# Refilling attention stacks by direct SBUF-to-SBUF transfers instead of through a scratch tensor in HBM

### What is the reference?

```python
x = x + xattn(layernorm(x), ctx, ctx, W_q, W_k, W_v, W_o, q_pos, k_pos, mask)
x = x + ffn(layernorm(x), W_exp, b_exp, up_weights, up_bias, down_weights, W_con, b_con, down_bias)

# xattn
scores = einsum('bhqd,bhkd->bhqk', Q, K) / sqrt(16) - slope[h] * (q_pos - k_pos)
scores = where(mask == 0, -inf, scores)
e = exp(scores - max(scores))
out = einsum('bhqk,bhkd->bhqd', e / (1 + sum(e)), V) @ W_o.T
# ffn
h = gelu(butterfly(x @ W_exp + b_exp) + up_bias)
y = butterfly(h) @ W_con + b_con + down_bias
```

### Which lines change?

The parts of a chunk are laid out plainly and moved from their SBUF buffer into the rows of the stack, 16 rows for each of six terms, without the scratch tensor. A half of a stack is now eight of the 16 heads over all four batches, where it was two batches over all heads, so that a run of one head is 512 tokens (1 KB). Score slots go head half by head half, and maxima and attention outputs are handled in pairs of batches of one head half; maxima go straight from `max_rows` into the stack. The wait of ScalarE before it overwrites a part is now on the stack's transfer instead of on the store.

```diff
-STACK_DMAS = 8
+STACK_DMAS = 14
+TERMS = ((0, 0), (0, 1), (0, 2), (1, 0), (1, 1), (2, 0))
-    part_scr = nc.dram_tensor("part_scr", (2, 2, 2, PARTS, DM, GT // 2), BF16).ap()
-    pos_scr = nc.dram_tensor("pos_scr", (2, 2, PARTS, P, GT // 2), BF16).ap()
-    max_scr = nc.dram_tensor("max_scr", (GB, PARTS * HEADS, P), BF16).ap()
+    pos_scr = nc.dram_tensor("pos_scr", (2, PARTS, G, HEADS, GT), BF16).ap()
...
-        stack_ = ((2, HEADS, GT // 2), BF16)
+        stack_ = ((2, HH, GT), BF16)
...
-                def store_parts(g, pieces):
-                    for n in pieces:
-                        wait_apart(sp, parts_done, 4 * g.n + n + 1)
-                        side, m = n // 2, n % 2
-                        sp.dma_start(part_scr[g.start % 2, side, :, :, m * P:(m + 1) * P, :].rearrange("f a p n -> p (f a) n"),
-                                     parts[:, n].rearrange("p f a n -> p (f a) n")).then_inc(parts_stored[side], 16)
-                def store_max(g, b):
-                    wait_apart(sp, turn_free, turn_at("rows", g, b) + 1)
-                    sp.dma_start(max_scr[b], max_rows[:, b, :]).then_inc(max_stored[b], 16)
-                def load_max(g, b):
-                    wait_apart(sp, max_stored[b], 16 * (g.n + 1))
-                    sp.dma_start(q_stack[g.start % 2][SCORE_ROWS:SCORE_ROWS_M, b // 2, :, b % 2 * P:(b % 2 + 1) * P],
-                                 max_scr[b].rearrange("(a h) n -> a h n", a=PARTS)).then_inc(max_in[b], 16)
-                def load_stacks(g, attend, half):
+                def move_max(g, n):
+                    s, u = divmod(n, 2)
+                    wait_apart(sp, turn_free, turn_at("rows", g, n) + 1)
+                    for b in range(2):
+                        sp.dma_start(q_stack[g.start % 2][SCORE_ROWS:SCORE_ROWS_M, s, :, (2 * u + b) * P:(2 * u + b + 1) * P],
+                                     max_rows[PARTS * HH * b:PARTS * HH * (b + 1), n, :]).then_inc(max_in[n], 16)
+                def move_parts(g, attend, half):
...
-                        for side in range(2):
-                            wait_apart(sp, parts_stored[side], 32 * (g.n + 1))
                     if attend is not None:
                         wait_apart(sp, bank_full[0][1], use(0, "exp", attend) + GB * (half + 1))
-                    for side, st, pieces in ((0, q_stack[r], [(0, 0, 3), (3, 0, 2), (5, 0, 1)]),
-                                             (1, k_stack[r], [(0, 0, 3), (3, 1, 2), (5, 2, 1)])):
-                        scr = part_scr[r, side, half].rearrange("a (i h) n -> (a i) (h n)", h=HEADS)
-                        to = st[:, half].rearrange("p h n -> p (h n)")
-                        for row, part, n in pieces:
-                            sp.dma_start(to[HD * row:HD * (row + n)], scr[HD * part:HD * (part + n)])\
+                    for side, st in ((0, q_stack[r]), (1, k_stack[r])):
+                        n = 2 * side + half
+                        wait_apart(sp, parts_done, 4 * g.n + n + 1)
+                        for row, term in enumerate(TERMS):
+                            sp.dma_start(st[HD * row:HD * (row + 1), half], parts[:, n, term[side]])\
                                 .then_inc(stack_in[r][half], 16)
...
                 def step(butterfly, maxima, attend, project, value):
                     if attend:
-                        store_max(attend, GB - 1)
+                        move_max(attend, GB - 1)
                     if project and project.start + 1 < G:
                         load_x(project.n + 1, (project.start + 1) % 2)
-                    if attend:
-                        load_max(attend, GB - 1)
...
                     if value:
-                        store_parts(value, (2, 3))
-                    with_max(store=0)
-                    if value:
-                        load_stacks(value, attend, 0)
-                    with_max(load=0)
-                    with_max(store=1)
-                    if value:
-                        load_stacks(value, attend, 1)
-                    with_max(load=1)
-                    with_max(store=2)
+                        move_parts(value, attend, 0)
+                    if maxima:
+                        move_max(maxima, 0)
+                    if value:
+                        move_parts(value, attend, 1)
+                    if maxima:
+                        move_max(maxima, 1)
+                        move_max(maxima, 2)
...
-                        r = g.start % 2
-                        for half in range(2):
-                            wait_apart(sp, stack_in[r][half], 16 * STACK_DMAS * round_of(g))
-                        store_parts(g, (0, 1))
...
                 def first_part(g, n):
-                    if n % 2 == 0:
-                        wait(act, parts_stored[n // 2], 32 * g.n)
+                    if g.start > 0:
+                        wait_apart(act, stack_in[(g.start - 1) % 2][n % 2],
+                                   16 * STACK_DMAS * ((g.start - 1) // 2 + g.turn + 1))
...
                 def score_half(slot, count, r, i, rows, transposed, with_masks):
-                    b, s = divmod(i, 2)
+                    s, b = divmod(i, GB)
...
     def side_order(w):
-        return w.T.reshape(DM, HEADS, HD).transpose(0, 2, 1).reshape(DM, DM)
+        return w.T.reshape(DM, 2, HH, HD).transpose(0, 1, 3, 2).reshape(DM, DM)
```

More of the change, by code:

```diff
@@ L129, in build @@
         mask_add = [sb(f"mask_add{r}", [P, 2, GB, P], BF16) for r in range(2)]
-        neg_max = sb("neg_max", [P, GB, HEADS])
+        neg_max = sb("neg_max", [P, GB, 2, HH])
         m_tmp = sb("m_tmp", [P, GB, 4, HEADS])
-        m_parts = sb("m_parts", [P, GB, PARTS, HEADS], BF16)
+        m_parts = sb("m_parts", [P, GB, 2, PARTS, HH], BF16)
         max_rows = sb("max_rows", [PARTS * HEADS, GB, P], BF16)
@@ L139, in build @@
         recip = sb("recip", [P, 2, HEADS])
-        attn = sb("attn", [P, GB, DM])
+        attn = sb("attn", [P, 2, GB, P])
         values_1 = sb("values1", [P, GB, HEADS, VW])
@@ L151, in build @@
             "project_mem",
-            [((GB, DM), F32), tokens, tokens, ((2, GT), F32), ((KD, GT), F32), ((4, 2, PARTS, GT // 2), BF16), *[weight] * 4],
+            [((GB, DM), F32), tokens, tokens, ((2, GT), F32), ((KD, GT), F32), ((4, PARTS, GT), BF16), *[weight] * 4],
             [((HC, DM + 1), F32), ((HC, DM), F32), ((FACTOR_N,), F32), ((HC, DM + 1), F32), *[((HC, P), F32)] * 2])
@@ L166, in build @@
             "odd_stack_mem", [stack_, stack_],
-            [((4, KD, DM), F32), ((2, GT), I32), ((2, GT), F32), ((2, GT), F32), ((2, 2, PARTS, GT // 2), BF16), ((2,), F32),
+            [((4, KD, DM), F32), ((2, GT), I32), ((2, GT), F32), ((2, GT), F32), ((2, PARTS, GT), BF16), ((2,), F32),
              ((2, DM), F32)],
@@ L223, in build @@
             sem(n) for n in ("part1_done", "part2_done", "parts_done"))
-        parts_stored = [sem(f"{side}_parts_stored") for side in ("q", "k")]
         mask_ready = sem("mask_ready")
@@ L228, in build @@
             sem(n) for n in ("m_over", "m_zero", "m_safe", "m_hi", "m_rest", "m_mid", "m_split"))
-        max_stored = [sem(f"max_stored{b}") for b in range(GB)]
-        max_in = [sem(f"max_in{b}") for b in range(GB)]
+        max_in = [sem(f"max_in{n}") for n in range(GB)]
         den_done = sem("den_done")
@@ L430, in mix_source_ready @@
                 eng.wait_ge(mix_out, n)
[L432 to L438, removed]
         last_block = (BLOCK_STAGES - 1) % 2
@@ L522, in load_stacks @@
                                 .then_inc(stack_in[r][half], 16)
[L523 to L526, removed]
+                        row = len(TERMS) * HD + (PARTS if side == 0 else 0)
+                        sp.dma_start(st[row:row + PARTS, half].rearrange("p h n -> p (h n)"),
+                                     pos_scr[side, :, bass.ds(g.n, 1), half * HH:(half + 1) * HH].rearrange("a g h n -> a (g h n)"))\
@@ L547, in step @@
                     if value:
-                        store_parts(value, (2, 3))
+                        move_parts(value, attend, 0)
[3 more added lines that the diff above has]
+                        move_parts(value, attend, 1)
                     if butterfly == "down mixes":
-                        sp.wait_ge(parts_stored[1], 32 * G)
+                        for half in range(2):
+                            sp.wait_ge(stack_in[(G - 1) % 2][half], 16 * STACK_DMAS * G // 2)
                         sp.dma_start(factors[:], up_factors).then_inc(factors_in, 16)
                         sp.dma_start(wet[:], w_exp_t).then_inc(wet_in, 16)
-                    with_max(store=0)
-                    if value:
-                        load_stacks(value, attend, 0)
-                    with_max(load=0)
-                    with_max(store=1)
-                    if value:
-                        load_stacks(value, attend, 1)
-                    with_max(load=1)
-                    with_max(store=2)
+                    if maxima:
```

(163 more changed lines are left out.)

2 lines of the change are left out of this document (removed).

### What does the profiler show before the change?

The page is one execution under the profiler, slowest core; times in us unless marked ns, Lnnn a source line. Parts: engine busy times, 40 slices in busy tenths (PEclk is TensorE's granted clock), DMA queues, the critical chain, the costliest instruction groups (busy, mean ns, idle before and its releaser), DMA issues. The chain is left out here.

```text
span 579.0 us, 11761 instructions
## 1 busy us (share of the span) xinstructions
PE 475.5 (82%) x4202; PEld 398.9 (69%) x4202; DVE 336.5 (58%) x687; ACT 291.9 (50%) x534; POOL 147.7 (26%) x314
## 2 busy tenths in 40 slices
PE   1755746988889897997478767979999999999996
PEld 1533634867668685785356546669998999999985
DVE  5873737577767666774483875534536445455442
ACT  3541334655556554564463763734555545455442
POOL 4322615234343433432120220011202022022010
PEclk9966969899979899798667997989999999999999
DMA  8979995977969789596794000000101101011011
GB/s 313 251 174 187 259 191 159 194 159 202 189 195 187 169 187 172 154 179 143 237 223 115 5 5 4 1 1 1 37 0 36 36 0 36 0 36 36 0 36 38
DMA packets 46840, 65.84 MB, mean 114 GB/s; under 512 B 7138, under 2 KB 38370, under 8 KB 43490
## 3 DMA queue, kind: packets, MB, share of 16 engines
q1 hardware_dynamic: 46804, 65.36, 46.4%
HBM read 47.39 MB, written 17.96 MB: 113 GB/s over the span
## 5 line engine op out<-in xcount | busy, mean ns | idle before, releaser
L830 DVE TENSOR_REDUCE neg_max<-psum 128x4 f32<-128x512 f32 x128 | 82.1, 683 | 60.9 <-PE psum L1023 60.7
L1334 PEld LDWEIGHTS psum<-attend_mem,attend_mem 128*128 128x128 f32 x768 | 97.9, 191 | 3.4
L1334 PE MATMUL psum<-attend_mem,attend_mem 128*128 128x256 f32 x768 | 100.2, 283 | 0.0
L1322 PE MATMUL psum<-project_mem,value_mem 128*128 128x512 f32 x384 | 96.3, 392 | 1.4 <-PEq L470 1.4
L1288 DVE TENSOR_TENSOR attend_mem<-odd_stack_mem,attend_mem 128x512 fp32r<-128x512 f32 x64 | 49.3, 770 | 82.4 <-ACT attend_mem L1274 82.4
L690 ACT ACTIVATE exps<-psum 128x512 f32<-128x512 f32 x128 | 68.9, 591 | 45.9 <-PE psum L1023 45.7
L1273 ACT ACTIVATE odd_stack_mem<-psum,hid_bias 128x512 f32<-128x512 f32 x64 | 44.2, 690 | 86.7 <-PE psum L1322 85.2
L1322 PEld LDWEIGHTS psum<-project_mem,value_mem 128*128 128x128 f32 x384 | 69.1, 189 | 13.8 <-issue 1.6
L1023 PE MATMUL psum<-attend_mem,attend_mem 102*128 102x128 bf16 (+1 forms) x512 | 48.1, 239 | 25.7 <-DMA attend_mem<-max_scr 21.0
L1023 PE MATMUL psum<-odd_stack_mem,odd_stack_mem 102*128 102x128 bf16 (+1 forms) x512 | 46.5, 236 | 21.2 <-DMA odd_stack_mem<-max_scr 10.1
L1023 PEld LDWEIGHTS psum<-attend_mem,attend_mem 102*128 102x128 bf16 (+1 forms) x512 | 36.0, 107 | 37.6 <-issue 26.2
(11 more groups left out here) (104 smaller groups left out, 777.2 us busy)
## 6 DMA issues: line engine op xcount, KB each, us to landing
part_scr<-project_mem SPq DMA_DIRECT2D x32, 384.0 KB, 4.1
attend_mem<-part_scr SPq DMA_DIRECT2D x16, 384.0 KB
odd_stack_mem<-part_scr SPq DMA_DIRECT2D x16, 384.0 KB
x_all<-in_x SPq DMA_DIRECT2D x8, 512.0 KB, 5.3
project_mem<-in_ctx_t SPq DMA_DIRECT2D x8, 512.0 KB, 4.2
value_mem<-in_masks SPq DMA_DIRECT2D x8, 512.0 KB, 9.3
attend_mem<-part_scr SPq DMA_DIRECT2D x16, 256.0 KB
odd_stack_mem<-part_scr SPq DMA_DIRECT2D x16, 256.0 KB
```

The lines of the kernel that those rows point to most:

```text
L830: nc.vector.tensor_reduce(neg_max[:, b, h:h + 4], SLOT[slot][:, q, :].rearrange("p (h n) -> p h n", n=P), AX_X, ALU.max, negate=True).then ...
L1322: last = nc.tensor.matmul(HB[c % HID_BUFS], w[:, k, cols], t[:, k, :], start=(n == 0), stop=(n == 5))
L1334: last = nc.tensor.matmul(Y[b // 2][:, (b % 2) * DM:(b % 2 + 1) * DM], t[:, c % HID_BUFS, tok], w[:, c, :], start=(c == 0 and i == 0 and b ...
```

### What were the times without the change?

| | before |
|---|---|
| time, median of 3 (us) | 580.88 |
| profiled execution: time / span (us) | 581.14 / 579.0 |
| PE, weight load, DVE, ACT, POOL busy (us) | 475.5, 398.9, 336.5, 291.9, 147.7 |
| mean granted TensorE clock, whole span | 0.915 |
| DMA: bytes / packets | 65.84 MB / 46840 |
| DMA issues of parts: stores; reads into the stacks | 32 of 384 KB; 32 each of 384, 256 and 128 KB |

### Faster or slower?

The edit cost 10.2% of the run time.

The changed kernel takes 637.98 us (median of four runs, 637.34 to 639.74) against 580.93 us before: a ratio of 1.1019, 95% interval 1.0976 to 1.1062. It is 57 us slower.

The account below looks back on a forecast made before the run. The prediction took TensorE's attention part to be bound by waits for transfers in one queue, 38.3 us between 40 and 320 us; keeping about 60% as gain, 581 - 23 = 558 us, range 536 to 588.

Parts of the forecast that it names:

- 7.8 us for the second half: Attention refills: a half stack of 1536 KB at 202 GB/s takes 7.8 us and, with landing, just fits.
- 10.6 us of room: Attention step: from the eighth score block, 173.84 us, to ScalarE's first read of the next query, 183.92, second about 0.55 later.
- the rival case: Attention refills: 16-row transfers reach half the rate, a half takes 15.6 us, kernel near 598 us; slower given 0.24.
- The new wait: Attention: a part's buffer is free only once the stack has it, so the second query chunk waits for the second half.
- A gain of the forecast kind: Attention: about 60% of TensorE's 38.3 us of listed waits for maxima and stack transfers removed, 23 us.

### Why was the prediction wrong?

The main cause: a refill is now written by transfers that each go to 16 neighbouring SBUF rows, and such transfers run at about 120 GB/s where those of 48, 32 and 16 rows ran at 195 to 202. A packet of 1 KB takes 127 ns; with nothing changed but the rows, spread six apart, it takes 46 ns and the kernel 567.24 us instead of 637.98. The neighbouring rows cost 71 us.

- **The step that failed: 7.8 us for the second half, first by its rate.** The prediction took 202 GB/s from transfers of mixed width, gave the second half of a stack 7.8 us from the eighth score block on, the last block that reads the old contents, and held that this "just fits" in the 10.6 us of room before ScalarE needs the part's buffer again. The room was right: 10.7 us in the step shown of the changed kernel, from that block at 197.18 us to the end of ScalarE's first query read at 207.87. But the half landed 24 us after that block. A half is 1.573 MB, 13.1 us at the 120 GB/s that the trace shows between 189 and 215 us. The shape of the destination went unpriced in the forecast, though it changed in the diff from 48, 32 and 16 rows to 16 throughout; only the rival case named it. Cutting the old kernel's reads from HBM into 16-row pieces, its packets still 8 KB, raised it from 581.03 to 624.74 us and its packets from 664 to 972 ns: neither the packets' size nor SBUF as the source is needed for the loss.
- **The page that bears on it.** The Trainium skill, SBUF — State Buffer, section "Door 1: The DMA port swizzle", says that a transfer's bandwidth depends on how many of 16 ports its partitions reach, and gives 104 GB/s for partitions 0 to 15, 189 for 0 to 31 and 196 for 0 to 63, for 1 MiB. This case's traces come near, without matching it: 118 to 123 GB/s with 16 neighbouring rows, in transfers of 128 KB one behind the other, and 195 to 202 with refills of up to 48. No run here shows the ports themselves.
- **The same step, by its place in the queue.** The prediction's rival case, narrow 16-row transfers at half the rate, was right in kind and too small: it priced them at 5 us beyond the room in each step, 598 us. The rate fell to 0.6, not to half. Put into the same sum, 13.1 us less 10.6 is 2.5 us in each of eight steps, 20 us on top of 558: about 578 us, no loss (an estimate). Yet ScalarE waited 8.5 to 13.8 us, eight times. The sum treated the second half as if it had the queue to itself from the eighth score block on. The first half was issued 8.4 us ahead of that block and takes 13 us, so the second stands behind the rest of it: issued from 199.75 us, landed at 221. Two halves in a row, 3.146 MB, are 26 us at 120 GB/s, and loads of masks and context, issued at 212.34 and 212.96 us, share the last stretch.
- **The new wait, seen but called harmless.** The prediction named the dependency: a part's buffer is free only when the stack has it. It is where most of the loss is paid. With ScalarE waiting for its own side of the half only, at the same slow rate, the kernel took 596.57 us, 41 us less, and still 16 more than before the change. A slow transfer and a wait for all of it are both needed for 57 us: with the wait as it is and fast packets there is no loss at all.
- **A gain of the forecast kind is there, its source not separated.** Round trips for maxima and the stores are gone, and so are TensorE's listed waits for them. With the rows spread, the changed kernel is 2.3% faster than the kernel before (0.9771, 0.9720 to 0.9821), 14 us where 23 were forecast. No run spread the rows of the kernel before, so how much of the 14 us the direct route gave, and how much the faster rows, is not shown. A wait of some 3 us in a step is left: the 12 narrow transfers of a half and its positions take SyncE 8.8 us to issue. That this issue time is what bounds it was read from the trace, with the queue's share at 0.50 to 0.68, and not tried.
- **The clock took part in the loss.** In the step shown TensorE stood from 210.81 to 222.51 us, and the granted clock was 0.50 from 215 to 225 us, the lower of its two levels, 1.2 GHz. Six key matmuls took 2.91 us after such a stand and 1.62 in the next block of the same step. How much of the 57 us this makes was not separated.

### What carries over to other kernels?

Before a transfer's rate is carried over to a new shape, look at how many SBUF rows it writes at once and how they lie: the bytes can fall while the rate falls by 40%, as here, and the transfer engines look just as busy. Where the consumer does not care for the order of rows, as in a contraction with both operands permuted alike, spreading them costs one slice expression. And when a buffer's release is moved from an early store to a late transfer, price that transfer with all that stands ahead of it in the queue.

### What did the runs show of the hardware that was not expected?

The kernel before was probably held back by its rows itself: its refill packets of 8 KB, onto 48, 32 or 16 neighbouring rows, took 664 ns, while the packets of 8,128 bytes by which it loads the factors of the feed-forward layer onto 128 rows took a median of 307 (256 packets). What spread rows would give that kernel was not run.

A packet's time tells how full the queue is as much as what it writes: in the changed kernel 1 KB packets take about 60 ns in the first microsecond of the refill at 190 us and about 159 from the third on. With spread rows and the same pace of issue no such growth is seen; the median stays at 46 ns.

And an issue by SyncE costs more for the new transfers, 0.64 us each (3.84 for six), than for the old ones, 0.42 (1.25 for three). After the spread the issuing engine seems to set the pace of a refill, and no longer the transfers; this was read from the trace and not tried.
